# Moving four of the eight int8 scalings of a decoder layer's hidden rows from VectorE to GpSimd, and reading the scale row from PSUM

## The chip, the cores and the metric

One Trainium2 chip, eight cores. Each core computes two of the sixteen batches on its own and no core talks to another. The metric is device time in microseconds of the slowest core. Engines are named as the profile names them: PE (TensorE matmul; PEld its weight loads), DVE (VectorE), ACT (ScalarE), POOL (GpSimd), SP (SyncE, which here only issues DMAs).

## The reference

One layer: a trajectory attention over the last eight token differences, a cross attention with sixteen heads, and a feed-forward stage with quantised activations and weights. Each is added to its input and layer-normalised. The change lies almost wholly in the last stage:

```python
def act_quant(x):                     # per token
    scale = 127.0 / clip(max(abs(x), axis=-1), 1e-05)
    return clip(round(x * scale), -128, 127) / scale

h = bit_linear(x, w1)                 # (16, 256, 512) -> (16, 256, 2048)
h = depthwise_conv1d(h)               # three taps along the tokens, plus a bias
h = silu(h)
y = bit_linear(h, w2)                 # act_quant(h) @ weight_quant(w2).T
x = layernorm(x + y)
```

So for each token the greatest absolute value over all 2048 hidden values has to be known before the first of them can be scaled and rounded.

## The kernel before

The five instruction streams are written by hand, one list of calls for each engine, and run in the order of the lists; semaphores tie them together. The two batches of a core are number 0 and number 1 (`f`, `c`, `a` or `b` in the functions), and their work is interleaved.

The hidden values of a batch lie as 16 tiles of 128 hidden channels x 256 tokens, float32, in `work` (as `h[f]`). Channels are on the partitions and tokens in the free dimension. Four tiles make a group (`HG` = 4, `NGRP` = 4), so a group is 128x1024. For each batch the last stage runs so:

- `ffn_up` (PE, L1707) makes two tiles in one PSUM bank. `up_centre` (ACT, L801) writes the middle tap into `h`, `up_sides` (DVE, L1213, four instructions) adds the outer two. `silu` (ACT, L808) works on a group in place.
- `hid_max` (DVE, L1222) takes the greatest absolute value over the tiles, first of groups 0 to 2, then of group 3, into `parts`. `hid_maxT` (PE, L1716) transposes, `hid_scales` (DVE, L1229 to L1234) makes 127/max as a diagonal matrix, `diag_row` (PE, L1683) spreads it into a row of 256 scales on every partition in PSUM, and `hid_row` (ACT, shown as L618 `rows<-ps_f` or `rows<-ps_x`) copies that row into SBUF (`rows`, in the code `sc2[f]`).
- `hid_mult` multiplies a group by the row. The DVE version (L1240, `parts<-work,rows`) writes int8 at once. The POOL version (L536, `work<-work,rows`) writes float32 in place, and ACT has to turn that into int8. `POOL_GROUPS[f]` is the first group that POOL takes: 2 and 3 of batch 0, 3 of batch 1.
- `hid_wide` (ACT, L618) turns int8 into bfloat16 (`work<-parts`, one instruction a group) and, for a group of POOL, makes the int8 first (`parts<-work`, one more).
- `ffn_down` (PE, L1726) multiplies by `w2`: 8 matmuls a group, 4 for each half of the tokens, into `ps_f` for batch 0 and `ps_x` for batch 1. `last_sum`, `last_moments` (DVE, L1245, L1039 to L1044), `rstd_last` (POOL) and `last_norm` (ACT, L652) finish each half, and SP stores it.

The order of the lists matters here. DVE does `hid_max(1, 0)` after its two multiplications of batch 0. PE does `hid_maxT(1)` after `ffn_down(0, 1)`, and `diag_row(1)` after `ffn_down(0, 2)`. ACT does `hid_row(1)` after the last `hid_wide` of batch 0.

In the first stage, `weights_low(1)` (DVE, L1111) prepares what `traj_window(1)` (PE, L1471) needs, and `traj_out(0, t)` (DVE, L1123) evicts the trajectories of batch 0.

Of the kernel before, what the change touches and what calls it, by code (L numbers as in the profile page):

```python
# [23 lines left out]
P = 128  # L24
# [4 lines left out]
ALU = mybir.AluOpType  # L29
# [19 lines left out]
def decoder_layer(nc, x, xn, ctxT, G, WqT, bq, WkT, bk, WvT, bv, WpT, bp, w1T, cw, cb, w2T,  # L49
                  c_ident, c_identb, c_mask, c_band, c_row, c_sel, out):  # L50
    B, S, D = x.shape
# [8 lines left out]
    HG = 4  # L60
    NGRP = HT // HG
# [4 lines left out]
    with ExitStack() as ctx:  # L66
        def sb(name, shape, dt=F32):
            return ctx.enter_context(nc.sbuf_tensor(name, shape, dt))
# [4 lines left out]
        def sems(name):  # L73

            return [sem(f"{name}{b}") for b in range(B)]
# [14 lines left out]
        onesf = sb("onesf", [P, P])  # L90
# [74 lines left out]
        sc2 = [rows[:, b] for b in range(B)]  # L165
# [6 lines left out]
        diag = sb("diag", [P, B, TT, P])  # L172
# [6 lines left out]
        h = [w.rearrange("p (t s) -> p t s", t=HT) for w in hwords]  # L179
        hq = [w[:, 0:HT * S // 2].bitcast(BF16).rearrange("p (t s) -> p t s", t=HT) for w in hwords]  # L180
        h8 = [w.bitcast(I8).rearrange("p (t s) -> p t s", t=HT) for w in swords]
# [18 lines left out]
        ps_g = ps_o, ps_z  # L200
        ps_a = [ps_x, ps_f]
        ring = [ps_f[:, 0], ps_f[:, 1], ps_y[:, 0], ps_y[:, 1], ps_o[:], ps_z[:]]
        ps_c = [ps_f, ps_x]
# [33 lines left out]
        f_sc, f_h8, f_hq, f_dn, f_y = sems("f_sc"), sems("f_h8"), sems("f_hq"), sems("f_dn"), sems("f_y")  # L237
# [8 lines left out]
        AV_SCALE, AV_MWP, AV_BLEND, AV_SHIFT, AV_SUM, AV_COEF = 7, 9, 11, 13, 14, 16  # L246
        CV = 2 * TT + 4

        POOL_GROUPS = [NGRP - 2, NGRP - 1]
        K_IN, V_IN, OX_IN = 16 * 12, 16 * 8, 16 * 16  # L250

        def wait(eng, s, value):

            if value > 0:
                eng.wait_ge(s, value)
# [221 lines left out]
        def _(pool):  # L477
            ts, tt = pool.tensor_scalar, pool.tensor_tensor
# [22 lines left out]
            def rstd(dst, var, mv, shift, s, base):  # L501

                power(dst, var, 1).then_inc(s, 1)
                ts(shift, mv[:, :, 0], -1.0, None, ALU.mult).then_inc(s, 1)
                pool.wait_ge(s, base + 2)
                tt(shift, shift, dst, ALU.mult).then_inc(s, 1)  # L506

                pool.wait_ge(s, base + 3)
# [5 lines left out]
            def rstd_mid(c, t):  # L514
                pool.wait_ge(c_var[c], t + 1)
                o = slice(t, t + 1)
                rstd(sm2[:, c, 1, o], sm2[:, c, 0, o], mv2[:, c, o], sm2[:, c, 7, o], c_pow[c], 3 * t)

            def rstd_last(f, t):
                pool.wait_ge(f_var[f], t + 1)  # L520
                o = slice(t, t + 1)
                rstd(sm3[:, f, 1, o], sm3[:, f, 0, o], mv3[:, f, o], sm3[:, f, 2, o], f_pow[f], 3 * t)
# [8 lines left out]
            def hid_mult(f, grp):  # L531


                pool.wait_ge(f_sc[f], 1)
                v = h[f][:, HG * grp:HG * grp + HG]
                tt(v, v, sc2[f][:, None, :].to_broadcast([P, HG, S]), ALU.mult).then_inc(f_hm[f], 1)  # L536
# [67 lines left out]
            att_low(7)  # L604
            rstd_mid(1, 0)
            rstd_mid(1, 1)
            hid_mult(0, 2)
            hid_mult(0, 3)
            hid_mult(1, 3)
            rstd_last(0, 0)  # L610
            rstd_last(0, 1)
# [4 lines left out]
        def _(act):  # L616
            def copy(dst, src, scale=1.0):
                return act.activation(dst, src, ACT.Copy, scale=scale)  # L618
# [186 lines left out]
            def silu(c, grp):  # L805
                act.wait_ge(c_y[c], 4 * (grp + 1))
                v = h[c][:, HG * grp:HG * grp + HG]
                act.activation(v, v, ACT.Silu).then_inc(c_h[c], 1)  # L808

            def hid_row(f):  # L810
                act.wait_ge(f_row[f], 1)
                copy(sc2[f], ps_c[f][:, 1, 0:S]).then_inc(f_sc[f], 1)

            def hid_wide(f, grp):

                g = slice(HG * grp, HG * grp + HG)

                act.wait_ge(f_h8[f], min(grp + 1, POOL_GROUPS[f]))
                if grp >= POOL_GROUPS[f]:
                    n = grp - POOL_GROUPS[f] + 1  # L820
                    act.wait_ge(f_hm[f], n)
                    copy(h8[f][:, g], h[f][:, g]).then_inc(f_hr[f], 1)
                    act.wait_ge(f_hr[f], n)
                copy(hq[f][:, g], h8[f][:, g]).then_inc(f_hq[f], 1)
# [155 lines left out]
            silu(1, 0)  # L980
            silu(1, 1)
            silu(1, 2)
            silu(1, 3)
            hid_wide(0, 0)
            hid_wide(0, 1)
            hid_wide(0, 2)
            hid_wide(0, 3)
# [11 lines left out]
        def _(dve):  # L999
            ts, tt, stt = dve.tensor_scalar, dve.tensor_tensor, dve.scalar_tensor_tensor  # L1000
# [107 lines left out]
            def weights_low(a):  # L1108
                dve.wait_ge(a_hi[a], 3)
                for t in range(TT):  # L1110
                    last = stt(wts[a][:, 1, t], ex[a][:, t], sm[:, a, 12, t:t + 1], wts[a][:, 0, t], ALU.mult,  # L1111
                               ALU.subtract)
                last.then_inc(a_lo[a], 1)

            def window_low(a):
                dve.wait_ge(a_hi[a], 4)
                tt(bw[a][:, 1], ps_a[a][:, 1].rearrange("p (g s) -> p g s", g=GTL), bw[a][:, 0], ALU.subtract
                   ).then_inc(a_lo[a], 1)

            def traj_out(a, t):  # L1120
                dve.wait_ge(a_g[a], AG_ROW)
                dve.wait_ge(a_pe[a], 5 + t)
                stt(dtm[a][:, t], ps_a[a][:, t], sm[:, a, 15, t:t + 1], xin[:, a, t], ALU.mult, ALU.add  # L1123
                    ).then_inc(a_y[a], 1)
# [79 lines left out]
            def up_sides(c, j):  # L1204

                dve.wait_ge(c_u[c], j + 1)
                bank = ps_up[c][j % len(ps_up[c])]
                for tap in (0, 2):
                    for i in range(2):
                        ht = 2 * j + i  # L1210
                        src = bank[:, i * S:i * S + S - 1] if tap == 0 else bank[:, i * S + 1:i * S + S]
                        dst = h[c][:, ht, 1:S] if tap == 0 else h[c][:, ht, 0:S - 1]
                        last = stt(dst, src, taps[:, ht, tap:tap + 1], dst, ALU.mult, ALU.add)  # L1213
                    last.then_inc(c_y[c], 1)
                    if tap == 0:
                        dve.wait_ge(c_y[c], 2 * j + 1)
# [20 lines left out]
            def hid_mult(f, grp):  # L1237
                dve.wait_ge(f_sc[f], 1)
                g = slice(HG * grp, HG * grp + HG)
                tt(h8[f][:, g], h[f][:, g], sc2[f][:, None, :].to_broadcast([P, HG, S]), ALU.mult  # L1240
                   ).then_inc(f_h8[f], 1)

            def last_sum(f, t):
                dve.wait_ge(f_dn[f], t + 1)
                stt(x2[:, f, t], ps_c[f][:, t], inv2[:, f, t:t + 1], x2[:, f, t], ALU.mult, ALU.add  # L1245
                    ).then_inc(f_y[f], 1)
# [56 lines left out]
            own_low(0)  # L1303
            weights_low(0)
            window_low(0)
            traj_out(0, 0)
            weights_low(1)
            traj_out(0, 1)
            traj_moments(0)
            window_low(1)  # L1310
# [100 lines left out]
            up_sides(1, 5)  # L1411
            up_sides(1, 6)
            up_sides(1, 7)
            hid_mult(0, 0)
            hid_mult(0, 1)
            hid_max(1, 0)
            hid_max(1, 1)
            hid_scales(1)
            hid_mult(1, 0)
            hid_mult(1, 1)  # L1420
            hid_mult(1, 2)
            last_sum(0, 0)
            last_sum(0, 1)
            last_moments(0, 0)
# [7 lines left out]
        def _(pe):  # L1432
            mm = pe.matmul
# [245 lines left out]
            def diag_row(f):  # L1679

                pe.wait_ge(f_dg[f], 1)
                for t in range(TT):
                    last = mm(ps_c[f][:, 1, t * P:(t + 1) * P], onesf[:], diag[:, f, t], start=True, stop=True)  # L1683
                last.then_inc(f_row[f], 1)

            def x_transposed(c, part):
# [9 lines left out]
            def ffn_up(c, j):  # L1696
                banks = ps_up[c]
                if j == 0:
                    pe.wait_ge(c_xqT[c], 2)
                    pe.wait_ge(prep_q, 4)  # L1700

                wait(pe, c_y[c], 2 * (j - len(banks) + 1))
                for i in range(2):
                    ht = 2 * j + i
                    for kt in range(DT):
                        for part in range(2):
                            last = mm(banks[j % len(banks)][:, i * S:(i + 1) * S], w1[:, kt, ht * P:(ht + 1) * P],  # L1707
                                      xqT[c][:, part, kt], start=(kt, part) == (0, 0), stop=(kt, part) == (DT - 1, 1))
                last.then_inc(c_up[c], 1)

            def hid_maxT(f):
                pe.wait_ge(f_mx[f], 2)
                for t in range(TT):
                    for half in range(2):
                        o = (2 * t + half) * P
                        last = pe.transpose(ps_c[f][:, 0, o:o + P], hm[f][:, half, t * P:(t + 1) * P], ident[:])  # L1716
                last.then_inc(f_mt[f], 1)
# [153 lines left out]
            ffn_up(1, 1)  # L1871
            ffn_up(1, 2)
            ffn_up(1, 3)
            hid_maxT(0)
            ffn_up(1, 4)
            ffn_up(1, 5)
            ffn_up(1, 6)
            ffn_up(1, 7)
# [56 lines left out]
```

## Time and profile before

| | |
|---|---|
| time, median of 2 runs | 249.98 us (240.63 and 259.33) |
| profiled execution | 242.36 us |
| span of its slowest core (core 0) | 240.6 us |
| spans of the eight cores | 232.0 to 240.6 us |
| PE busy (matmul) | 181.1 us, 75% of the span |
| PE busy (weight load) | 109.0 us, 45% |
| DVE busy | 161.2 us, 67% |
| ACT busy | 145.9 us, 61% |
| POOL busy | 50.9 us, 21% |

The span goes from the first to the last instruction of a core; 1.8 us of the execution's time lie outside it. Shares of a whole span say little here, since each stage has another bound. In the last 50 us, DMA moves nearly nothing until the output is stored.

### The profile page before, as it was taken

How to read it: one execution, taken by the hardware profiler on the slowest of the kernel's cores; microseconds unless marked ns; L12 is line 12 of the kernel's file. 1: busy time of each engine (PE TensorE's matmuls, PEld its weight loads, DVE VectorE, ACT ScalarE, POOL GpSimd, SP SyncE). 2: the span in 40 equal slices, each digit the busy share in tenths (PEclk: the TensorE clock that was granted, in tenths of full speed). 3: DMA queues.
4: the chain of work that ended last, by engine and by line, in shares of the span. 5: the costliest groups of instructions: out<-in, count | busy, mean ns of one | idle time of the engine just before them, and what ended most of it. 6: DMA issues, size and time to landing. Idle time of an engine off the chain costs nothing.

```text
span 240.6 us, 3656 instructions; the slowest of 8 cores (232.0 to 240.6 us)
## 1 busy us (share of the span) xinstructions
PE 181.1 (75%) x1358; PEld 109.0 (45%) x1358; DVE 161.2 (67%) x289; ACT 145.9 (61%) x210; POOL 50.9 (21%) x68
## 2 busy tenths in 40 slices
PE   0338289999999999999849995398956978087570
PEld 0225163664357745655424542264635866033230
DVE  0497617187246785887734558727799999996972
ACT  2461857729947875688453737738199545790462
POOL 0222391825100033102000022200400001600532
PEclk9999869999999999999975599569999999559996
DMA  4899329269674997796741220131000000000012
GB/s 115 242 315 302 113 63 310 94 197 268 65 94 127 240 150 77 108 324 150 210 82 19 70 105 4 22 49 16 3 0 0 3 0 1 0 0 3 0 68 106
DMA packets 52504, 24.76 MB, mean 103 GB/s; under 512 B 43331, under 2 KB 44931, under 8 KB 51846
## 3 DMA queue, kind: packets, MB, share of 16 engines
q1 hardware_dynamic: 52486, 24.53, 43.2%
q8 instruction: 11, 0.18, 0.3%
q14 instruction: 7, 0.06, 0.1%
HBM read 19.80 MB, written 2.10 MB: 91 GB/s over the span
## 4 chain that ended last, share of the span: by engine, by line
PE 39%; DVE 25%; SPq 14%; ACT 8%; DMA 7%; issue 5%; POOL 1%; DVEq 0%; ACTq 0%; POOLq 0%
DVE work L1213 8%; SPq L374 7%; DVE parts L1222 6%; SPq L380 5%; DMA ctxb<-in_ctxT 4%; PE ps_f L1707 4%; DMA rawb<-in_w2T 3%; PE ps_f L1673 3%; DVE parts L1240 2%; PE ps_y L1512 2%; PE ps_x L1451 2%; PE ps_f L1512 2%; PE ps_x L1673 2%; PE ps_f L1525 2%; PE ps_f L1451 2%
## 5 line engine op out<-in xcount | busy, mean ns | idle before, releaser
L482 POOL TENSOR_TENSOR sm<-sm,halves 128x1 f32<-128x1 f32 (+1 forms) x14 | 9.6, 689 | 73.3 <-DVE sm L1044 60.1
L1707 PE MATMUL ps_f<-ctxb,w 128*128 128x256 f16 x128 | 16.9, 296 | 4.8 <-DVE work L1213 3.6
L1159 DVE TENSOR_REDUCE nmax<-ps_x 128x2 f32<-128x512 f32 (+1 forms) x24 | 15.7, 685 | 4.7 <-PE ps_x L1588 3.8
L1213 DVE SCALAR_TENSOR_TENSOR work<-ps_f,taps,work 128x255 f32<-128x255 f32 x32 | 13.8, 477 | 7.3 <-ACT work L801 6.9
L646 ACT ACTIVATE q8a<-rawb,wsc 128x2048 int8<-128x2048 f32 x8 | 16.0, 1998 | 3.8 <-DVE wsc L1027 3.2
L628 ACT ACTIVATE w<-rawb 128x2048 int8<-128x2048 f32 x8 | 15.2, 1904 | 4.1 <-DMA rawb<-in_w2T 4.1
L536 POOL TENSOR_TENSOR work<-work,rows 128x1024 f32<-128x1024 f32 x3 | 8.1, 2700 | 43.1 <-ACT rows L618 43.1
L1707 PEld LDWEIGHTS ps_f<-ctxb,w 128*128 128x128 fp8e4 x128 | 13.2, 106 | 8.7 <-DVE work L1213 4.5
L1726 PE MATMUL ps_f<-w,work 128*128 128x512 fp8e4 x32 | 9.5, 459 | 8.1 <-ACT work L618 8.1
L1171 DVE RECIPROCAL qkn<-ps_o 128x256 f32<-128x256 f32 x8 | 14.1, 1756 | 1.4 <-PE ps_o L1654 1.3
L1222 DVE TENSOR_REDUCE parts<-work 128x256 f32<-128x3072 f32 (+1 forms) x4 | 14.6, 3679 | 0.0
L801 ACT ACTIVATE work<-ps_f,cbc,taps 128x256 f32<-128x256 f32 x16 | 8.1, 559 | 10.0 <-PE ps_f L1707 9.9
L1015 DVE TENSOR_SCALAR w<-q8a 128x2048 fp8e4<-128x2048 int8 x8 | 9.6, 1223 | 2.8 <-ACT q8a L646 2.7
L754 ACT ACTIVATE qkn<-ps_y 128x512 f32<-128x512 f32 x12 | 7.0, 592 | 6.6 <-PE ps_y L1624 4.4
L618 ACT ACTIVATE work<-parts 128x1024 bf16<-128x1024 int8 x8 | 8.5, 1056 | 3.8 <-DVE parts L1240 3.5
L652 ACT ACTIVATE xin<-xin,sm 128x512 f32<-128x512 f32 x8 | 6.4, 811 | 7.1 <-POOL sm L506 7.1
L528 POOL TENSOR_TENSOR parts<-qkn,parts 128x256 f16<-128x256 f32 x8 | 5.3, 672 | 24.5 <-ACT parts L618 24.4
L754 ACT ACTIVATE pt<-ps_y 128x512 f32<-128x512 f32 x12 | 7.0, 592 | 4.6 <-PE ps_y L1624 3.9
L1707 PE MATMUL ps_x<-ctxb,w 128*128 128x256 f16 x64 | 7.3, 273 | 3.2 <-ACT ctxb L618 2.2
L567 POOL TENSOR_TENSOR wp<-rawb,wp 128x2048 f16<-128x2048 f32 x1 | 4.1, 4063 | 25.9 <-ACT wp L618 25.9
L1726 PEld LDWEIGHTS ps_f<-w,work 128*128 128x128 bf16 x32 | 3.6, 114 | 12.9 <-ACT work L618 8.3
L808 ACT ACTIVATE work<-work 128x1024 f32<-128x1024 f32 x8 | 8.2, 1058 | 1.8 <-DVE work L1213 1.7
(272 smaller groups left out, 468.3 us busy)
## 6 DMA issues: line engine op xcount, KB each, us to landing
rawb<-in_w1T SPq DMA_DIRECT2D x5, 1024.0 KB, 8.8
rawb<-in_w2T SPq DMA_DIRECT2D x5, 1024.0 KB, 8.8
work<-qkn SPq DMA_DIRECT2D x24, 64.0 KB, 3.4
xin<-in_x SPq DMA_DIRECT2D x2, 512.0 KB, 9.4
work<-in_xn SPq DMA_DIRECT2D x2, 512.0 KB, 10.1
ctxb<-in_ctxT SPq DMA_DIRECT2D x2, 512.0 KB, 9.7
rawb<-in_WvT SPq DMA_DIRECT2D x1, 1024.0 KB, 12.8
rawb<-in_WkT SPq DMA_DIRECT2D x1, 1024.0 KB, 16.1
```

Of the source, the lines that this page charges most:

```text
L374: sp.dma_start(vx[i::8, b], vsrc[i]).then_inc(v_in[b], 16)
L380: sp.dma_start(dst[32 * r:32 * r + 32, :, 32 * c:32 * c + 32], src[32 * c:32 * c + 32, part].rearrange("p g t i -> p g (t i)")).then_inc(l ...
L628: act.activation(own, raw[k % RAW], ACT.Abs, accum_out=msum[:, 4 * two + i:4 * two + i + 1]).then_inc(prep_sum, 1)
L646: act.activation(q8[m % 2], raw[k % RAW], ACT.Identity, scale=wsc[:, s:s + 1]).then_inc(prep_q8, 1)
L754: act.activation(pt[u % 2][:, s], ps_y[:, (3 * u + s) % 2], ACT.Exp, scale=HEAD_SCALE).then_inc(d_e, 1)
L1159: dve.tensor_reduce(dst, ps_x[:, (3 * u + s) % 2].rearrange("p (g k) -> p g k", g=heads), AX.X, ALU.max).then_inc(d_mx, 1)
L1171: dve.reciprocal(on[u % 2], ps_o[:, S:2 * S]).then_inc(d_ri, 1)
L1213: last = stt(dst, src, taps[:, ht, tap:tap + 1], dst, ALU.mult, ALU.add)
L1222: dve.tensor_reduce(hm[c][:, half], h[c][:, groups].rearrange("p t s -> p s t"), AX.X, ALU.max, apply_absolute_value=True).then_inc(f_mx[c ...
L1673: last = mm(ps_c[c][:, t], ox[:, c, kt, l, t * P:(t + 1) * P], wp[:, r, kt], start=(kt, i) == (0, 0), stop=False)
L1707: last = mm(banks[j % len(banks)][:, i * S:(i + 1) * S], w1[:, kt, ht * P:(ht + 1) * P], xqT[c][:, part, kt], start=(kt, part) == (0, 0), ...
L1726: last = mm(ps_c[f][:, t], hq[f][:, ht, t * P:(t + 1) * P], w2[:, ht], start=ht == 0, stop=ht == HT - 1)
```

## The change

- POOL multiplies all four groups of batch 0 (before: two) and groups 2 and 3 of batch 1 (before: group 3). DVE keeps groups 0 and 1 of batch 1.
- The row of scales is made in another PSUM tensor (`ps_g[f]`, that is `ps_o` or `ps_z`, in place of a half of `ps_f` or `ps_x`). DVE's multiplication reads the row there; POOL goes on reading the copy in SBUF. DVE still waits for that copy.
- `weights_low(1)` on DVE comes ahead of `traj_out(0, 0)`.
- `hid_maxT(0)` on PE comes behind `ffn_up(1, 4)`.
- `hid_wide(0, 0)` on ACT comes ahead of `silu(1, 3)`.

```diff
-        POOL_GROUPS = [NGRP - 2, NGRP - 1]
+        POOL_GROUPS = [0, NGRP - 2]
...
             rstd_mid(1, 1)
+            hid_mult(0, 0)
+            hid_mult(0, 1)
             hid_mult(0, 2)
             hid_mult(0, 3)
+            hid_mult(1, 2)
             hid_mult(1, 3)
...
             def hid_row(f):
                 act.wait_ge(f_row[f], 1)
-                copy(sc2[f], ps_c[f][:, 1, 0:S]).then_inc(f_sc[f], 1)
+                copy(sc2[f], ps_g[f][:, 0:S]).then_inc(f_sc[f], 1)
...
-                act.wait_ge(f_h8[f], min(grp + 1, POOL_GROUPS[f]))
+                wait(act, f_h8[f], min(grp + 1, POOL_GROUPS[f]))
...
             silu(1, 2)
+            hid_wide(0, 0)
             silu(1, 3)
-            hid_wide(0, 0)
             hid_wide(0, 1)
...
-                tt(h8[f][:, g], h[f][:, g], sc2[f][:, None, :].to_broadcast([P, HG, S]), ALU.mult
+                tt(h8[f][:, g], h[f][:, g], ps_g[f][:, None, 0:S].to_broadcast([P, HG, S]), ALU.mult
                    ).then_inc(f_h8[f], 1)
...
             window_low(0)
+            weights_low(1)
             traj_out(0, 0)
-            weights_low(1)
             traj_out(0, 1)
...
             up_sides(1, 7)
-            hid_mult(0, 0)
-            hid_mult(0, 1)
             hid_max(1, 0)
             hid_max(1, 1)
             hid_scales(1)
             hid_mult(1, 0)
             hid_mult(1, 1)
-            hid_mult(1, 2)
             last_sum(0, 0)
...
-                    last = mm(ps_c[f][:, 1, t * P:(t + 1) * P], onesf[:], diag[:, f, t], start=True, stop=True)
+                    last = mm(ps_g[f][:, t * P:(t + 1) * P], onesf[:], diag[:, f, t], start=True, stop=True)
...
             ffn_up(1, 3)
+            ffn_up(1, 4)
             hid_maxT(0)
-            ffn_up(1, 4)
             ffn_up(1, 5)
```

The lines of the changed kernel behind the first edit of a list are numbered up to 3 higher. DVE in the last stage, before, from the scales of batch 0 on (L1213 is `up_sides(1, ...)`, L1240 `hid_mult`, L1222 `hid_max`):

```order
L1234 TENSOR_SCALAR diag<-ident,sm 128x128 x2
L1213 SCALAR_TENSOR_TENSOR work<-ps_x,taps,work 128x255 x8
L1213 SCALAR_TENSOR_TENSOR work<-ps_y,taps,work 128x255 x8
L1240 TENSOR_TENSOR parts<-work,rows 128x1024 x2
L1222 TENSOR_REDUCE parts<-work 128x256 x2
L1229 TENSOR_REDUCE sm<-ps_x 128x2
L1230 TENSOR_SCALAR sm<-sm 128x2
L1231 TENSOR_SCALAR inv<-sm,wsc 128x2
L1232 RECIPROCAL sm<-sm 128x2
L1234 TENSOR_SCALAR diag<-ident,sm 128x128 x2
L1240 TENSOR_TENSOR parts<-work,rows 128x1024 x3
L1245 SCALAR_TENSOR_TENSOR xin<-ps_f,inv,xin 128x512 x2
```

The same place of DVE after the change:

```order
L1237 TENSOR_SCALAR diag<-ident,sm 128x128 x2
L1216 SCALAR_TENSOR_TENSOR work<-ps_x,taps,work 128x255 x8
L1216 SCALAR_TENSOR_TENSOR work<-ps_y,taps,work 128x255 x8
L1225 TENSOR_REDUCE parts<-work 128x256 x2
L1232 TENSOR_REDUCE sm<-ps_x 128x2
L1233 TENSOR_SCALAR sm<-sm 128x2
L1234 TENSOR_SCALAR inv<-sm,wsc 128x2
L1235 RECIPROCAL sm<-sm 128x2
L1237 TENSOR_SCALAR diag<-ident,sm 128x128 x2
L1243 TENSOR_TENSOR parts<-work,ps_z 128x1024 x2
L1248 SCALAR_TENSOR_TENSOR xin<-ps_f,inv,xin 128x512 x2
```

The two multiplications ahead of the maximum are gone, and two stand where three stood; their second operand is now in `ps_z`.

ACT in the last stage, after the change, from the copy of batch 0's row on (L811 is `silu`, L621 the copies of `hid_row` and `hid_wide`):

```order
L621 ACTIVATE rows<-ps_o 128x256
L804 ACTIVATE work<-ps_y,cbc,taps 128x256 x2
L811 ACTIVATE work<-work 128x1024 x3
L621 ACTIVATE parts<-work 128x1024
L621 ACTIVATE work<-parts 128x1024
L811 ACTIVATE work<-work 128x1024
L621 ACTIVATE parts<-work 128x1024
...
L621 ACTIVATE rows<-ps_z 128x256
L621 ACTIVATE work<-parts 128x1024 x2
L621 ACTIVATE parts<-work 128x1024
L621 ACTIVATE work<-parts 128x1024
L621 ACTIVATE parts<-work 128x1024
```

Two copies now stand ahead of the last `silu`, each group of batch 0 has two copies, and batch 1 has six where it had five.

PE around the maxima of batch 0, the difference between the two (`-` before, `+` after; L1716 is `hid_maxT`, L1683 `diag_row`):

```order
 L1707 MATMUL ps_y<-ctxb,w 128x256 x32
+L1707 MATMUL ps_x<-ctxb,w 128x256 x16
 L1716 MATMUL ps_f<-ident,parts 128x128 x4
-L1707 MATMUL ps_x<-ctxb,w 128x256 x32
+L1707 MATMUL ps_x<-ctxb,w 128x256 x16
 L1707 MATMUL ps_y<-ctxb,w 128x256 x32
-L1683 MATMUL ps_f<-diag,onesf 128x128 x2
+L1683 MATMUL ps_o<-diag,onesf 128x128 x2
```

One `ffn_up` of 16 matmuls has moved ahead of the four transposes, and the row is written to `ps_o`.

## Rows read from the trace of the kernel before

**Rows 1.** The chain that ended last: start us, us, engine, written tile, line.

```profile
211.27 7.25 DVE parts L1222 x2
...
218.57 0.67 PE ps_x L1716 x4
...
222.23 4.52 DVE parts L1240 x2
...
227.88 4.50 PE ps_x L1726 x20
232.41 0.76 DVE xin L1245
```

**Rows 2.** The timeline, batch 0's multiplications: start us, us, engine, line, operation, out<-in.

```profile
195.67 3.67 PE L1707 MATMUL ps_x<-ctxb,w 128*128 128x256 f16 x32 [1.03 <-DVE work L1213]
...
200.60 0.68 DVE L1229 TENSOR_REDUCE sm<-ps_f 128x2 f32<-128x512 f32 x1
...
203.84 4.67 POOL L536 TENSOR_TENSOR work<-work,rows 128x1024 f32<-128x1024 f32 x2 [29.30 <-ACT rows L618]
204.49 2.95 ACT L808 ACTIVATE work<-work 128x1024 f32<-128x1024 f32 x3
...
209.01 2.35 DVE L1240 TENSOR_TENSOR parts<-work,rows 128x1024 int8<-128x1024 f32 x2
```

**Rows 3.** The timeline, batch 1's multiplications and ACT's copies.

```profile
222.23 5.64 DVE L1240 TENSOR_TENSOR parts<-work,rows 128x1024 int8<-128x1024 f32 x3 [1.22 <-ACT rows L618]
222.27 3.38 POOL L536 TENSOR_TENSOR work<-work,rows 128x1024 f32<-128x1024 f32 x1 [13.76 <-ACT rows L618]
...
228.87 1.04 ACT L618 ACTIVATE parts<-work 128x1024 int8<-128x1024 f32 x1
...
229.94 1.06 ACT L618 ACTIVATE work<-parts 128x1024 bf16<-128x1024 int8 x1
```

**Rows 4.** Instructions on tile `rows`: duration ns least/median/most, first and last start.

```profile
L1240 DVE TENSOR_TENSOR parts<-work,rows x5: 1211/1217/3367, 209.0 to 226.7; 128x1024 int8<-128x1024 f32 x5
L536 POOL TENSOR_TENSOR work<-work,rows x3: 2357/2361/3382, 203.8 to 222.3; 128x1024 f32<-128x1024 f32 x3
```

**Rows 5.** The timeline, DVE beside long POOL instructions in earlier stages.

```profile
17.52 2.12 POOL L574 TENSOR_TENSOR parts<-ctxb,parts 128x1024 f16<-128x1024 f32 x1
...
17.60 1.23 DVE L1054 TENSOR_TENSOR work<-ps_x,work 128x1024 f16<-128x1024 f32 x1 [0.18 <-ACT work L618]
18.74 0.92 DVE L1061 TENSOR_SCALAR sm<-sm 128x2 f32<-128x2 f32 x1
...
50.24 1.29 DVE L1039 BATCH_NORM_STATS2 st<-work 128x6 f32<-128x512 f32 x2
...
57.98 2.13 POOL L574 TENSOR_TENSOR parts<-ctxb,parts 128x1024 f16<-128x1024 f32 x1 [2.32 <-ACT parts L618]
...
59.26 1.29 DVE L1039 BATCH_NORM_STATS2 st<-work 128x6 f32<-128x512 f32 x2
```

**Rows 6.** PE in windows of 1 us: width, busy us (instructions), granted clock, DMA share, GB/s.

```profile
204.00:205.00 1.00, 0.00 (x0) 1.00 0.00 0
...
206.00:207.00 1.00, 0.00 (x0) 0.50 0.00 0
...
211.00:212.00 1.00, 0.64 (x2) 0.50 0.00 0
...
216.00:217.00 1.00, 1.00 (x6) 1.00 0.00 0
```

**Rows 7.** The timeline, around `traj_out(0, 0)` and `weights_low(1)` in the first stage.

```profile
43.85 0.91 ACT L618 ACTIVATE work<-work,sm 128x256 f16<-128x256 f32 x2
...
47.80 0.75 DVE L1123 SCALAR_TENSOR_TENSOR work<-ps_x,sm,xin 128x512 f32<-128x512 f32 x1 [3.59 <-POOL sm L498]
...
48.46 0.87 DVE L1111 SCALAR_TENSOR_TENSOR work<-work,sm 128x256 f16<-128x256 f32 x2
...
49.46 0.75 DVE L1123 SCALAR_TENSOR_TENSOR work<-ps_x,sm,xin 128x512 f32<-128x512 f32 x1
```

## The prediction

> **What bounds the kernel now.** I read the chain that ended last first, from its end. Its last 30 us are one string through DVE: the maximum of batch 1 from 211.27 to 218.5, the transposes, scales and row of batch 1 until 222.2, DVE's three multiplications (two of them on the chain, 4.52 us), one copy of ACT, 20 matmuls from 227.88, and from 232.41 the closing sums, statistics and normalisation [rows 1]. So what ends the kernel is when DVE may begin the maximum of batch 1, and how long it takes from the scale row to the last `ffn_down(1, 3)`. Then I read the timeline of both places. In the first, DVE multiplies two groups of batch 0 for 2.35 us (209.01 to 211.36) right ahead of the maximum, which needs nothing from them; POOL had begun its two at 203.84 and was done at 208.5 [rows 2]. In the second, POOL's instruction lasts 3.38 us and DVE's three last 5.64 [rows 3], though the least of each are 2.36 and 1.21 us [rows 4]. The rows fit an exclusive turn: DVE 1.21, then POOL 2.36 while DVE waits, then DVE's second, which with its wait lasts 3.37 (the most in [rows 4]: 1.0 to 2.2 us of waiting and 1.21 of work, by either end), and then DVE's third.
>
> **The change part by part.**
>
> *DVE's multiplications of batch 0 go.* The maximum starts at 209.01 in place of 211.27 [rows 1, 2]: 2.26 us earlier. Its input, `silu` of groups 0 to 2, is done at 207.44 before [rows 2], about 208.05 after (next part), so nothing else holds it. The second part of the maximum, at about 214.5, needs `silu(1, 3)`.
>
> *`hid_maxT(0)` behind `ffn_up(1, 4)`.* `ffn_up(1, 4)` waits for `up_sides(1, 0)` and starts at 195.67 either way [rows 2]. The four transposes (0.67 us for the same four in batch 1 [rows 1]) now lie between it and the next `ffn_up`, so PE's last `ffn_up` and `diag_row(0)` come about 0.6 us later, and POOL starts at 204.45, not 203.84. DVE reads the transposed maxima at 200.60 [rows 2] and they are there by 198.2 (195.67, one of two `ffn_up` in 3.67, and 0.67), so DVE loses nothing. If that cover were gone the cost would be up to 0.67 us.
>
> *POOL takes four groups of batch 0.* 4 x 2.36 [rows 4] from 204.45: done at 206.8, 209.2, 211.5 and 213.9. ACT's list: three `silu` until 208.05, the two copies of group 0 until 210.2 (1.04 + 1.06, with gaps 2.13 a pair [rows 3]), `silu(1, 3)` until 211.3, then pairs that end at 213.4, 215.5 and 217.7. `silu(1, 3)` is 1.1 us later than before but 3 us ahead of its use at 214.5. ACT, not POOL, sets the pace, and is free before the row of batch 1 comes at 219.5.
>
> *What the maximum meets.* From 209.0 to 213.9 DVE's reduction runs beside POOL's multiplications, which it never did before. No row shows a large reduction from SBUF beside POOL. The nearest is two BATCH_NORM_STATS2 from SBUF in 1.29 us beside a POOL instruction that lasted until 60.11 [rows 5]: they started at 59.26 without waiting and took as long as two of them at 50.24 with POOL idle. I take the reduction at its old 7.25 us. The other bound: a TENSOR_SCALAR on 128x2 took 0.92 us and ended when POOL did (17.52 + 2.12 = 19.64) [rows 5], so some DVE instructions with one SBUF input do wait for POOL. If the reduction were of that kind it would wait for POOL's instructions in flight: start at 211.5, its second part behind POOL's fourth, done at 221.2 in place of 216.3, 4.9 us. The Trainium skill, SBUF — State Buffer, section "Who interferes with whom", says that on this chip a reduction never contends with GpSimd, while a tensor_scalar can; by it the 4.9 us are excluded and the sum below stands. The same section's rule for two-input instructions agrees with the turns in [rows 3].
>
> *The row of batch 1.* Everything between the maximum and DVE's restart took 222.23 - 218.52 = 3.7 us [rows 1] and keeps its order: `hid_maxT(1)` at 216.3 stands behind `ffn_down(0, 0)` and `(0, 1)`, which begin at 210.3 and 213.7 and end before 216.3 unless the clock stays low for all of the second. `diag_row(1)` stands behind `ffn_down(0, 2)`, as before. So DVE restarts at 219.97.
>
> *DVE's two multiplications of batch 1, row from PSUM.* No row has this instruction. Bounds: 1.21 (both inputs in SBUF, undisturbed) and 3.37 (disturbed) [rows 4]. The nearest row is the 128x1024 TENSOR_TENSOR with one input in PSUM and one in SBUF: 1.23 us, begun 0.08 us after a POOL instruction that ran twice as long [rows 5]. I take 1.2, so DVE ends at 221.2 and 222.35. POOL, likewise undisturbed, ends its two at 222.35 and 224.7.
>
> *ACT and PE behind them.* ACT: group 0 from 221.2 to 222.3, group 1 to 223.4, two pairs of 2.13 to 227.7. PE: first matmul at 222.35; a matmul took 4.50/20 = 0.225 us [rows 1]; four groups back to back make the 28th at 228.65, and by ACT's pace (227.7, then four matmuls, 0.9) it is 228.6. PE and ACT are level here: making one faster alone gains nothing. Before, the 28th ended at 232.4 [rows 1]. So the tail from the row on shortens from 10.2 to 8.7 us, **1.5 us** beside the 2.26: **3.75 us** in all. DVE's closing sums of batch 0 (before 223 to 226) and POOL's after 224.7 fall into the wait for PE; behind 228.65 the chain of 232.41 to the end repeats itself.
>
> *Early stage.* `weights_low(1)` needs ACT's rows that end at 44.76, and DVE idles 3.59 us before 47.80; its 0.87 us fit there. But DVE's next step, `traj_out(0, 1)` at 49.46, started 0.13 us after `weights_low(1)` ended, when PE's sum was there [rows 7]; it stays. I count 0 (at most 0.1).
>
> **The sum.** 242.36 - 2.26 - 1.5 = 238.6 us, against the profiled execution. The two timed runs lie at 240.63 and 259.33, 18.7 us apart; the profiled one is near the lower. The same 3.75 us off the lower run gives 236.9, off the median 249.98 gives 246.2.
>
> **The rivals.**
>
> 1. *The reduction waits for POOL.* For it: the TENSOR_SCALAR above; against it: the statistics. 4.9 - 3.75 = 1.1 us lost, 243.5. If DVE gets the turn first at 209.2 and POOL's last two wait until 216.4, ACT's row copy of batch 1 comes behind the last pair of batch 0, at 223.2 in place of 219.5, and the end is about 242.
> 2. *The row in PSUM doesn't end the turns.* Then DVE, POOL, DVE, POOL take 219.97 to 221.2, 223.5, 224.7 and 227.1; ACT ends at 230.0, the 28th matmul at 230.9, and the gain is 1.5: 240.9. Against it are the 1.23 us above and `up_sides`, whose input from PSUM ran beside POOL's two at 2.36 each.
> 3. *POOL is the wrong engine.* It is twice as slow as DVE (2.36 against 1.21 [rows 4]), and each group of its costs ACT a second copy. At the disturbed 3.38 each [rows 4], POOL's second group would be ready at 226.7, ACT done at 228.9, the 28th matmul at 229.8: 239.8. The Trainium skill, GPSIMD Engine Reference, section "Engine selection", says to put elementwise work on VectorE, GpSimd being about two times slower; the ratio agrees. It costs time here only if POOL is late, and by the undisturbed rows it is 0.8 us early (224.7 against 225.5).
> 4. *PE's clock, the one that ends slower.* PE was idle from 204 on, and the granted clock fell, from 1.00 at 204 (2.4 GHz) to 0.50 at 206 (1.2 GHz); PE resumed at 211.36 and the clock was back at 1.00 at 216 [rows 6]. After the change PE resumes at 210.3, and between `ffn_down(0, 0)` at low clock (8 x 0.45 until 213.9) and the next, ready at 213.4, there is no gap, but by only 0.5 us. If the clock stayed low for batch 1's 32 matmuls at 0.45, the 32nd would end at 222.35 + 14.4 = 236.75 and the last sum start then, not at 234.29: 244.8. If batch 0's third and fourth group ran low too, the row and PE would come another 3 us later: 247.8. It turns the sign once 17 of the 28 matmuls run low (17 x 0.225 = 3.8). Against it: before, the clock was back at 1.00 by 216 [rows 6], and the 20 matmuls from 227.88 ran at 0.225 [rows 1] although PE had waited for ACT right ahead of them.
>
> **How the numbers follow.** The forecast 0.66 (its own range 237.3 to 240.0), rival 1 0.10, rival 2 0.07, rival 3 0.07, rival 4 0.10. The range must also hold how the timed runs lie around the profiled one, which no term explains: it goes from 235.5 (a little below 236.9) to 247.0 (past 246.2, and all rivals but the worst of the fourth). A measurement of this kernel tells about 2%, 4.8 us, from no change. My sum is 1.6%, so most of the forecast and rivals 1 to 3 fall within 2%; the slowest core's work ahead of the last stage varies by more than the missing 1.1 us between cores (spans 232.0 to 240.6), which gives faster by over 2% 0.25. Slower by over 2% needs the worst of rival 4 or something unseen: 0.06. Within 2%: 0.69.
>
> **What would show it.** In the profile after: the L1225 pair at 7.2 to 7.3 us and starting right behind `up_sides(1, 7)` (longer: rival 1); DVE's L1243 at 1.2 each and all six of POOL's L536-like rows at 2.36 (longer: rivals 2, 3); the time from DVE's restart to the last sum of batch 1 at 8.7 us; PE at 0.225 us a matmul in batch 1's `ffn_down` (0.45: rival 4). The prediction is wrong if the maximum starts late because `silu` is late, or if ACT, with two copies for six groups, falls behind and delays the row of batch 1.

## The result

The changed kernel's median is 240.74 us (28 runs, 233.19 to 250.29), that of the kernel before 243.77 us (26 runs, 239.3 to 259.33). The ratio is 0.968, with a 95% interval from 0.962 to 0.974: faster by 2.6 to 3.8%. The forecast was 238.6 us and a gain of 3.75 us or 1.6%, with 0.69 on "within 2%" and 0.25 on "faster by over 2%". Its range, 235.5 to 247.0, holds the median, but it is so wide that it holds the median of before as well. The medians differ by 3.0 us, or 1.2%. The profiled execution took 238.95 us, 3.4 less than before (242.36): its slowest core came to the last stage 0.3 us later than that of before.

The ratio says more than the medians because it compares only executions that count as fast, of the changed kernel two of the 28 (233.19 and 233.92 us). Which of before it took is not on record, but the twelve within 1.5% of its shortest have a median of 241.4 us, and 233.6 over 241.4 is 0.967. In the later runs the kernel before also had executions of 235.89 and 236.55 us, and against these 233.19 is 1.1 and 1.4% less. So most of what the 3.2% holds beyond the medians' 1.2% is a matter of which executions are compared, and no stage has to account for it.

Three groups change engine, and not four as the title says: groups 0 and 1 of batch 0 and group 2 of batch 1, here called (0, 0), (0, 1) and (1, 2). DVE's multiplications go from five to two.

A measure is needed that the stages ahead don't blur: within the profiled execution of before, the last `up_sides` starts between 200.1 and 208.6 us, by the core. I take for each core the time from the start of the last `up_sides` instruction to the start of the first closing sum of batch 1 (`last_sum(1, 0)`), and call it **the last stage**. On core 0 of the kernel before it is 208.6 to 232.4, 23.8 us, and between 23.8 and 23.9 on all eight cores. After the change it is 20.1 to 20.2 on all eight: **3.7 us less**. These are the two ends on the slowest core after the change (DVE instructions by tile, with least/median/most ns, then first and last start):

```profile
L1216 DVE SCALAR_TENSOR_TENSOR work<-ps_y,taps,work x16: 471/474/484, 197.5 to 208.9; 128x255 f32<-128x255 f32 x16
...
L1248 DVE SCALAR_TENSOR_TENSOR xin<-ps_x,inv,xin x2: 741/746/750, 229.0 to 230.8; 128x512 f32<-128x512 f32 x2
```

### The profile page after: what moved, and what is told of

It is laid out like the page before. It is cut to its first block, busy times and chain, and to the rows that moved or that the text cites. A ratio compares the mean times of both kernels' runs of the same rounds, so it can differ in the third digit from the quotient of the medians.

```text
span 237.2 us, 3658 instructions; the slowest of 8 cores (227.0 to 237.2 us)
## 1 busy us (share of the span) xinstructions
PE 178.7 (75%) x1358; PEld 108.6 (46%) x1358; DVE 157.1 (66%) x286; ACT 148.7 (63%) x213; POOL 57.4 (24%) x71
## 4 chain that ended last, share of the span: by engine, by line
PE 39%; DVE 22%; SPq 14%; DMA 9%; ACT 8%; issue 6%; POOL 1%; DVEq 0%; ACTq 0%; POOLq 0%
DVE work L1216 8%; SPq L374 7%; DMA ctxb<-in_ctxT 5%; DVE parts L1225 5%; SPq L380 4%; PE ps_f L1707 4%; DMA rawb<-in_w2T 4%; PE ps_x L1726 3%; PE ps_y L1512 2%; PE ps_f L1673 2%; PE ps_x L1673 2%; PE ps_f L1512 2%; PE ps_f L1525 2%; PE ps_x L1451 2%; PE ps_f L1451 2%
## 5 line engine op out<-in xcount | busy, mean ns | idle before, releaser
L536 POOL TENSOR_TENSOR work<-work,rows 128x1024 f32<-128x1024 f32 x6 | 14.0, 2369 | 36.3 <-ACT rows L621 36.3
L1225 DVE TENSOR_REDUCE parts<-work 128x256 f32<-128x3072 f32 (+1 forms) x4 | 14.7, 3715 | 0.0
L1726 PE MATMUL ps_f<-w,work 128*128 128x512 fp8e4 x32 | 8.8, 430 | 6.3 <-ACT work L621 6.3
L621 ACT ACTIVATE work<-parts 128x1024 bf16<-128x1024 int8 x8 | 8.5, 1057 | 1.5 <-DVE parts L1243 1.3
L1451 PE MATMUL ps_x<-guide,work 128*128 128x256 f16 x24 | 5.1, 405 | 5.4 <-DVE work L1057 5.4
L1451 PE MATMUL ps_f<-guide,work 128*128 128x256 f16 x24 | 4.4, 370 | 5.5 <-DVE work L1057 5.5
```

The source lines that it names most:

```text
L1225: dve.tensor_reduce(hm[c][:, half], h[c][:, groups].rearrange("p t s -> p s t"), AX.X, ALU.max, apply_absolute_value=True).then_inc(f_mx[c ...
L1451: last = mm(ps_a[a][:, 0, t * NG:(t + 1) * NG], dTs[a][:, l, kt, t * P:(t + 1) * P], gt[:, r, kt], start=(kt, i) == (0, 0), stop=(kt, i) = ...
L1726: last = mm(ps_c[f][:, t], hq[f][:, ht, t * P:(t + 1) * P], w2[:, ht], start=ht == 0, stop=ht == HT - 1)
```

## The profile after

The chain that ended last, from its last 30 us, against [rows 1] (start us, us, engine, written tile, line):

```profile
208.51 0.87 DVE work L1216 x2
209.39 1.84 DVE parts L1225
211.23 3.50 issue
214.73 1.97 DVE parts L1225
216.74 0.67 PE ps_x L1716 x4
...
219.97 0.39 ACT rows L621
220.39 1.23 DVE parts L1243
221.65 1.06 ACT work L621
222.76 6.25 PE ps_x L1726 x28
229.03 0.76 DVE xin L1248
```

The maximum (L1225) follows `up_sides` directly; the 3.50 us of "issue" lie inside its first, long instruction. It ends at 216.70. In [rows 1] 20 matmuls stood on the chain behind DVE's multiplications; now 28 do, right behind the first copy.

The timeline of the same core, POOL, DVE and ACT around both rows of scales, against [rows 2] and [rows 3]:

```profile
186.90 7.32 DVE L1225 TENSOR_REDUCE parts<-work 128x256 f32<-128x3072 f32 x2
...
204.58 9.34 POOL L536 TENSOR_TENSOR work<-work,rows 128x1024 f32<-128x1024 f32 x4 [29.73 <-ACT rows L621]
205.23 2.95 ACT L811 ACTIVATE work<-work 128x1024 f32<-128x1024 f32 x3
...
208.07 1.06 ACT L621 ACTIVATE parts<-work 128x1024 int8<-128x1024 f32 x1
...
209.30 7.38 DVE L1225 TENSOR_REDUCE parts<-work 128x256 f32<-128x3072 f32 x2
...
210.27 4.99 PE L1726 MATMUL ps_f<-w,work 128*128 128x512 fp8e4 x16 [6.26 <-ACT work L621]
...
216.21 1.06 ACT L621 ACTIVATE work<-parts 128x1024 bf16<-128x1024 int8 x1
...
220.39 2.35 DVE L1243 TENSOR_TENSOR parts<-work,ps_z 128x1024 int8<-128x1024 f32 x2 [1.22 <-ACT rows L621]
220.44 4.68 POOL L536 TENSOR_TENSOR work<-work,rows 128x1024 f32<-128x1024 f32 x2 [6.52 <-ACT rows L621]
...
222.76 7.10 PE L1726 MATMUL ps_x<-w,work 128*128 128x512 fp8e4 x32 [1.09 <-ACT work L621]
```

POOL's four last 9.34 us, 2.34 each, through the whole of which DVE works. The maximum beside them lasts 7.38 us; the same two in batch 0, with POOL idle, last 7.32 in the timeline of this core. Behind the second row DVE and POOL run together, 1.18 and 2.34 us an instruction, where [rows 3] had 5.64 for three and 3.38 for one. The tile `rows` says the same of all six of POOL's, against [rows 4]:

```profile
L536 POOL TENSOR_TENSOR work<-work,rows x6: 2359/2369/2382, 204.6 to 222.7; 128x1024 f32<-128x1024 f32 x6
```

## The experiments

There are twelve runs. The diffs are against the kernel after the change, unless one says "before". Each result is the last stage by the measure above, over eight cores, and its times where they tell something.

**1. The change again, twice, and its early part alone.** No diff for the first two; the third is the kernel before with this:

```diff
             window_low(0)
+            weights_low(1)
             traj_out(0, 0)
-            weights_low(1)
```

> The changed kernel once more, to see how large its gain is. Theory A (all of the gain lies in the last stage): from the last up_sides to the last closing sum of batch 1 a core takes 20.1 us on every core where it took 23.8, and the time falls by 3.7 us, a ratio near 0.984; what the first measurement had beyond that is spread of the work ahead, and the ratio comes nearer to 0.984. Theory B (the change also shortened something ahead of the last stage): the ratio stays near 0.968 and the cores reach the last up_sides some 3 to 4 us earlier than before.

> The kernel before with only the swap of weights_low(1) ahead of traj_out(0, 0). Theory A: no change, ratio 1.00, last stage 23.8 us. Theory B, if this swap is what shortened the part ahead: faster by about 3.9 us, ratio 0.984.

> The changed kernel once more, timed. Theory A (the gain is the 3.7 us of the last stage, whatever the spread of the work ahead does to single comparisons): last stage 20.1 us on all cores, and the lower quarter of all core spans 3.5 us below that of the kernel before. Theory B (a second gain of about 4 us lies ahead of the last stage): core spans 7 us lower.

The last stage was 20.1 to 20.2 us in both repeats and 23.8 to 23.9 with the early part alone. From the first normalisation of batch 0 (ACT, `x<-work`) to the first scores it is 20.2 or 20.3 us on all eight cores of before and after, and on the six cores of the early part alone whose mean clock was above 0.9, so nothing was gained there. That stretch begins behind the swap of `weights_low(1)`. The stretch around the swap, from ACT's last `work<-work,sm` ahead of it (43.85 in [rows 7]) to that normalisation, is 9.6 us on all eight cores of before and after and on the same six. Behind the scores the cores of one execution differ: from the normalisation to the first `up_sides` of batch 0 they take 99.7 to 107.9 us before and 99.5 to 107.1 after, and from there to the last `up_sides` 47.2 to 47.5 in both. The early part alone was timed at a ratio of 1.06 (1.039 to 1.081). It sets executions of 251.2 and 253.66 us against three of before of 236.55 to 239.76, while its stages are those of before. So I compared the spans of all cores in all runs instead of the slowest core of each. The lower quarter lies at 228.7 us for the first repeat (64 spans) and 232.1 for before beside it (88), and at 229.3 (48) and 232.7 (88) for the second. That is 3.4 us both times: theory A. Theory B would have needed 7. For the early part alone it is 231.8 (64), 0.3 from before.

**2. Only the row in PSUM, from before.**

```diff
-                copy(sc2[f], ps_c[f][:, 1, 0:S]).then_inc(f_sc[f], 1)
+                copy(sc2[f], ps_g[f][:, 0:S]).then_inc(f_sc[f], 1)
...
-                tt(h8[f][:, g], h[f][:, g], sc2[f][:, None, :].to_broadcast([P, HG, S]), ALU.mult
+                tt(h8[f][:, g], h[f][:, g], ps_g[f][:, None, 0:S].to_broadcast([P, HG, S]), ALU.mult
...
-                    last = mm(ps_c[f][:, 1, t * P:(t + 1) * P], onesf[:], diag[:, f, t], start=True, stop=True)
+                    last = mm(ps_g[f][:, t * P:(t + 1) * P], onesf[:], diag[:, f, t], start=True, stop=True)
```

> The kernel before with only the row made in another PSUM bank and read there by DVE's multiplications; the groups stay as they were. Theory A: DVE's three multiplications of batch 1 last 3.6 us in place of 5.64, POOL's one 2.36 in place of 3.38, and from the last up_sides to the last closing sum it is 22.3 us (1.5 less than 23.8). Rival (the row in PSUM does not end the turns): 5.6 us and 23.8 us.

22.2 to 22.3 us: 1.5 less than before, as theory A has it. Its timeline behind the second row, on core 6:

```profile
230.89 3.48 DVE L1240 TENSOR_TENSOR parts<-work,ps_z 128x1024 int8<-128x1024 f32 x3 [1.22 <-ACT rows L618]
...
230.93 2.35 POOL L536 TENSOR_TENSOR work<-work,rows 128x1024 f32<-128x1024 f32 x1 [13.76 <-ACT rows L618]
```

With the same work in both, against [rows 3]: 3.48 for 5.64, 2.35 for 3.38.

**3. Two groups of batch 0 back on DVE.**

```diff
-        POOL_GROUPS = [0, NGRP - 2]
+        POOL_GROUPS = [NGRP - 2, NGRP - 2]
...
-            hid_mult(0, 0)
-            hid_mult(0, 1)
             hid_mult(0, 2)
...
             up_sides(1, 7)
+            hid_mult(0, 0)
+            hid_mult(0, 1)
             hid_max(1, 0)
```

> The changed kernel with groups 0 and 1 of batch 0 back on DVE, ahead of the maximum of batch 1; POOL keeps two groups of each batch. Theory A: the maximum starts 2.3 us later, and the last stage takes 20.1 + 2.3 = 22.4 us. Rival (POOL's length hides the shift, or beside POOL the maximum had been slowed): less than 1 us lost, 21 us.

22.2 to 22.3 us, 2.1 to 2.2 lost; the reduction then lasts 7.26 to 7.28 beside an idle POOL, where the change has 7.36 to 7.39. The two parts, 2.2 and 1.5, make up the whole 3.7. That leaves nothing for the group of batch 1 that moved, (1, 2): experiment 6 tests it.

**4. The row read from SBUF again.**

```diff
-                tt(h8[f][:, g], h[f][:, g], ps_g[f][:, None, 0:S].to_broadcast([P, HG, S]), ALU.mult
+                tt(h8[f][:, g], h[f][:, g], sc2[f][:, None, :].to_broadcast([P, HG, S]), ALU.mult
```

> The changed kernel with DVE's multiplications reading the row from its copy in SBUF again (the row is still made in the other PSUM bank). Theory (with two inputs in SBUF, DVE and POOL take turns): DVE 1.2, POOL 2.4, DVE 1.2, POOL 2.4 us one after the other, so that DVE's pair lasts 4.7 us in place of 2.35 and POOL's pair 7.1 in place of 4.7; ACT ends 2.4 us later, and the last stage takes 22.5 us in place of 20.1. Rival (the gain of the tail came from moving a group, not from where the row lies): 20.1 to 20.6 us.

22.2 to 22.3 us, and the turns are back:

```profile
221.81 4.51 DVE L1243 TENSOR_TENSOR parts<-work,rows 128x1024 int8<-128x1024 f32 x2 [1.22 <-ACT rows L621]
...
221.86 6.69 POOL L536 TENSOR_TENSOR work<-work,rows 128x1024 f32<-128x1024 f32 x2 [6.51 <-ACT rows L621]
...
227.47 5.97 PE L1726 MATMUL ps_x<-w,work 128*128 128x512 fp8e4 x24 [1.39 <-ACT work L621]
...
232.62 0.75 DVE L1248 SCALAR_TENSOR_TENSOR xin<-ps_x,inv,xin 128x512 f32<-128x512 f32 x1 [2.96 <-PE ps_x L1726]
```

DVE 4.51 and POOL 6.69 where the change has 2.35 and 4.68. So 2.1 to 2.2 us of the changed kernel's 3.7 hang on one operand, more than the 1.5 of experiment 2. Behind the turns ACT now has six copies and not five, and PE's last 24 matmuls, which wait for them, take 5.97 us where they took 5.35 before. The gain that is left, 1.5 us, is what rival 2 gave for this case. With the row in SBUF, the move of group (1, 2) costs some 0.6 us: from DVE's restart to the last sum it is 10.8 us here and was 10.2 before.

**5. Both moved calls back, then each alone.**

```diff
-            hid_wide(0, 0)
             silu(1, 3)
+            hid_wide(0, 0)
...
-            ffn_up(1, 4)
             hid_maxT(0)
+            ffn_up(1, 4)
```

> The changed kernel with hid_maxT(0) ahead of ffn_up(1, 4) and silu(1, 3) ahead of hid_wide(0, 0) again. Theory (both moves are hidden behind DVE): the scale row of batch 0 comes 0.6 us earlier, and the last stage stays at 20.1 us, plus or minus 0.1. Rival (the moves were needed for the gain): 20.6 us or more.

This missed: 20.9 to 22.1 us. The move that I had called hidden was worth 0.8 to 2.0. So I split the two (the first alone puts back `silu`, the second alone `hid_maxT`):

> The changed kernel with silu(1, 3) ahead of hid_wide(0, 0) again, and nothing else. Theory (PE meets the first two groups of batch 0 at low clock and must be through with them before it can transpose the maxima of batch 1, so ACT's first copies must not wait for silu): ffn_down(0, 0) starts about 2 us later relative to the maximum, the transposes wait for PE, and the last stage takes 21 to 22 us. Rival (it was the place of hid_maxT(0) that mattered when both were put back): 20.1.

> The changed kernel with hid_maxT(0) ahead of ffn_up(1, 4) again, and nothing else. Theory: hidden behind DVE, POOL starts 0.5 us earlier and the last stage stays at 20.1 us. Rival: 21 us or more.

With `silu` back: 21.0 to 21.8 us. With `hid_maxT` back: 20.1 on all eight. Core 1 of the kernel with `silu` back, timeline of ACT, PE and DVE:

```profile
208.76 1.06 ACT L811 ACTIVATE work<-work 128x1024 f32<-128x1024 f32 x1 [1.25 <-DVE work L1216]
209.73 1.04 ACT L621 ACTIVATE parts<-work 128x1024 int8<-128x1024 f32 x1
...
211.91 5.97 PE L1726 MATMUL ps_f<-w,work 128*128 128x512 fp8e4 x16 [8.57 <-ACT work L621]
217.72 0.60 PE L1716 MATMUL ps_x<-ident,parts 128*128 128x128 f32 x4
...
218.35 0.69 DVE L1232 TENSOR_REDUCE sm<-ps_x 128x2 f32<-128x512 f32 x1 [2.34 <-PE ps_x L1716]
```

ACT idles 1.25 us for `silu`'s input, and its first copies come only then. PE starts its first 16 matmuls of `ffn_down` at 211.91, 3.3 us after the maximum began; in the change it is 1.0. They run at low clock first, and `hid_maxT(1)` stands behind them: DVE waits 2.34 us for it, not 0.75. PE in windows of 1 us, the same core (width, busy, granted clock, DMA share, GB/s):

```profile
207.00:208.00 1.00, 0.00 (x0) 0.50 0.00 0
...
215.00:216.00 1.00, 1.00 (x4) 0.50 0.00 0
216.00:217.00 1.00, 1.00 (x4) 0.65 0.00 0
217.00:218.00 1.00, 1.00 (x8) 1.00 0.00 0
```

Four matmuls a us at 0.50, the lower level of 1.2 GHz. The cores differ in when the clock came back: the 16 matmuls last 5.2 to 6.1 us, DVE waits 1.60 to 2.47, and what this wait is above 0.75 is, within 0.1 us, what the last stage is above 20.1 (21.0 to 21.8) on each of the eight. The late start alone would have cost nothing, by an estimate: the second eight wait for ACT's second pair until 213.9, and at 0.223 us each they would end at 215.7, before the maximum does at 216.0.

With the calls as changed DVE waits 0.75 us on all eight cores. On core 6 the 16 matmuls end at 215.3, well before the maximum at 216.7. But the room is not large: on cores 2, 3, 5 and 7 they last 6.4 to 6.6 us and end with the maximum. Core 5 of the change:

```profile
207.10 7.39 DVE L1225 TENSOR_REDUCE parts<-work 128x256 f32<-128x3072 f32 x2
208.07 6.58 PE L1726 MATMUL ps_f<-w,work 128*128 128x512 fp8e4 x16 [6.26 <-ACT work L621]
...
215.24 0.69 DVE L1232 TENSOR_REDUCE sm<-ps_x 128x2 f32<-128x512 f32 x1 [0.75 <-PE ps_x L1716]
```

**6. Three groups of batch 1 on DVE.**

```diff
-        POOL_GROUPS = [0, NGRP - 2]
+        POOL_GROUPS = [0, NGRP - 1]
...
-            hid_mult(1, 2)
             hid_mult(1, 3)
...
             hid_mult(1, 1)
+            hid_mult(1, 2)
             last_sum(0, 0)
```

> The changed kernel with group 2 of batch 1 on DVE again, so that DVE has three and POOL one and ACT five copies in place of six. Theory (behind the row PE's matmuls are the bound and ACT's copies stand 0.3 us above them): DVE's three last 3.6 us, PE runs its 32 matmuls without a gap, and the last stage takes 19.8 us in place of 20.1. Rival (ACT's second copies are the bound): 1 us faster, 19.1. Second rival (moving the group to POOL was itself a gain): 20.5 or more.

20.0 to 20.1 us, no change: neither the 0.3 of my theory nor either rival. Its 32 matmuls last 7.08 us from 221.77, those of the change 7.10 from 222.76. So PE alone bounds the stretch behind the row in both, and the second copy of a group costs nothing there. It follows too that moving group (1, 2) to POOL gained nothing: the tail's 1.5 us come from the operand, and the maximum's 2.2 us from the two groups of batch 0.

**7. DVE starts without waiting for ACT's copy of the row.** PE writes batch 1's row a second time, for ACT, into `ps_y`. (The Trainium skill, PSUM — Partial Sum Buffer, section "PSUM bank collisions raise a hardware error", says that two engines, VectorE and ScalarE among them, must not access one PSUM bank at the same time on the same partitions, reads included; no run here shows that, and the second row keeps to it.)

```diff
-                for t in range(TT):
-                    last = mm(ps_g[f][:, t * P:(t + 1) * P], onesf[:], diag[:, f, t], start=True, stop=True)
-                last.then_inc(f_row[f], 1)
+                for row in ([ps_g[f], ps_y[:, 0]] if f else [ps_g[f]]):
+                    for t in range(TT):
+                        last = mm(row[:, t * P:(t + 1) * P], onesf[:], diag[:, f, t], start=True, stop=True)
+                    last.then_inc(f_row[f], 1)
...
-                act.wait_ge(f_row[f], 1)
-                copy(sc2[f], ps_g[f][:, 0:S]).then_inc(f_sc[f], 1)
+                act.wait_ge(f_row[f], 1 + f)
+                copy(sc2[f], (ps_y[:, 0] if f else ps_g[f])[:, 0:S]).then_inc(f_sc[f], 1)
...
             def hid_mult(f, grp):
-                dve.wait_ge(f_sc[f], 1)
+                dve.wait_ge(f_row[f], 1)
```

> The changed kernel, with PE writing the row of batch 1 a second time into a free bank for ACT's copy, and DVE waiting for PE's row alone instead of ACT's copy. Theory (the wait for the copy is on the path): DVE starts its multiplications 0.45 us earlier, ACT and PE follow, and the last stage takes 19.7 us in place of 20.1. Rival (POOL's or PE's share behind it takes the time back): 20.1.

20.0 to 20.1 us, at most 0.1 gained, so the rival. DVE does start after 0.80 us of idle time, not 1.22, but POOL, which needs the copy, starts 0.9 us behind it, and ACT waits for POOL's second group:

```profile
218.74 2.35 DVE L1243 TENSOR_TENSOR parts<-work,ps_z 128x1024 int8<-128x1024 f32 x2 [0.80 <-PE ps_z L1684]
...
219.64 4.68 POOL L536 TENSOR_TENSOR work<-work,rows 128x1024 f32<-128x1024 f32 x2 [6.99 <-ACT rows L621]
...
224.42 1.06 ACT L621 ACTIVATE parts<-work 128x1024 int8<-128x1024 f32 x1 [0.17 <-POOL work L536]
```

**8. Both of the last two**, which takes that wait away:

> The second row for batch 1 together with three groups of batch 1 on DVE. Alone the first gave 20.0 us and the second 20.1 us for the last stage (the changed kernel: 20.1). Theory (PE's 32 matmuls bound the stretch behind the row; with the second row alone POOL's late pair took 0.3 us of the 0.4 back, and with one group on POOL that cannot be): DVE starts 0.4 us earlier, PE runs without a gap, 19.7 us. Rival (something else behind the row holds the end): 20.0.

19.6 to 19.7 us on all cores, as expected, from two edits that gave at most 0.1 alone.

```profile
220.10 3.48 DVE L1242 TENSOR_TENSOR parts<-work,ps_z 128x1024 int8<-128x1024 f32 x3 [0.80 <-PE ps_z L1684]
...
222.47 7.08 PE L1727 MATMUL ps_x<-w,work 128*128 128x512 fp8e4 x32 [0.23 <-ACT work L620]
```

PE runs without a gap from 0.23 us after its last work of batch 0. The times lean the same way (median 237.61 us; beside it the change 239.56, before 241.87), but 0.4 us is far below what they can tell; the last stage shows it.

## Why the prediction was right, and where it was not

- *The maximum 2.26 us earlier*: right. It follows `up_sides` at once, and undoing it costs 2.1 to 2.2 us (experiment 3).
- *The reduction beside POOL at its old length*: 7.38 us for 7.25 or 7.32 without. Rival 1's 4.9 us are excluded. The Trainium skill, SBUF — State Buffer, section "Who interferes with whom", has the rule that on this chip a reduction doesn't contend with GpSimd; this trace agrees within 0.1 us.
- *From the maximum to DVE's restart, 3.7 us*: right, 216.70 to 220.39.
- *The tail from the row on, 1.5 us*: predicted 10.2 to 8.7, measured from DVE's restart at 220.39 to the sum at 229.03: 8.64. Experiments 2 and 4 show the operand in PSUM as its cause from both sides, 1.5 and 2.2 us. Rival 2 is out, and its price was right: with the row back in SBUF the gain is 1.5 us.
- *Rival 3, POOL late*: out by 2.34 us an instruction. But experiment 7 shows how near it is: a start 0.9 us later is enough.
- *"PE and ACT are level here: making one faster alone gains nothing"*: borne out for ACT, as one copy fewer gained nothing (experiment 6). The 0.3 us that the expectation of experiment 6 put on ACT's copies were not there: PE is the bound. The 28 matmuls took 6.25 us, 0.223 each, not 0.225.
- *Rival 4, the clock*: it had the right place and did not come about. PE resumed 0.97 us behind the maximum's start (the working had 1.3), and its 16 matmuls took 4.9 to 6.6 us, by the core. That no core lost time by it was close: on four of the eight these matmuls end only as the maximum does. What I failed to see is how much hangs on the copies ahead of `silu(1, 3)`, which let PE get through its low-clock matmuls in time. The working assumed an early start of PE but never priced that edit, and the expectation of experiment 5 called it hidden; it is worth 0.9 to 1.7 us alone.
- *Group (1, 2) to POOL*: the working gives it no price of its own, and it has none (experiment 6).
- *Early stage 0*: right (experiment 1). One thing in it was missed: `weights_low(1)` has two inputs in SBUF, and where it stands now a long instruction of POOL runs until 47.21, so the pair took 1.97 us, not 0.87 [rows 7]. It looks like the turns of [rows 3]; no run tests it apart. DVE was idle there anyway.
- *The sum, 3.75 us*: 3.7 measured in the last stage. That the profiled execution came within 0.4 us of 238.6 is in part luck, as its slowest core could have come to the last stage earlier or later. **What failed is the last step, from the sum to the chances**: "within 2%" had 0.69, and the ratio says 3.2%. The last stage supports 1.5% and the medians give 1.2%. The working had no term for what lies between a core's own gain and the ratio, and here that is some 1.7 to 2%, as much as the gain itself.

```profile
43.13 4.08 POOL L567 TENSOR_TENSOR wq<-rawb,wq 128x2048 f16<-128x2048 f32 x1 [5.04 <-ACT wq L621]
...
45.92 1.97 DVE L1114 SCALAR_TENSOR_TENSOR work<-work,sm 128x256 f16<-128x256 f32 x2 [0.59 <-ACT work L621]
...
49.10 0.75 DVE L1126 SCALAR_TENSOR_TENSOR work<-ps_x,sm,xin 128x512 f32<-128x512 f32 x1 [1.21 <-POOL sm L498]
```

These are rows of POOL and DVE in the early stage after the change (core 6); DVE still idles 1.21 us before `traj_out(0, 0)`.

## What to carry to other kernels

If VectorE and GpSimd share elementwise work, look at what each instruction reads: two SBUF inputs on VectorE made the two engines take turns, and moving one small operand to PSUM gave both their full speed. When an engine's queue holds a step that others wait for behind work that may run at low clock, start that work as early as its inputs allow, even ahead of something that seems as urgent. Where the work ahead scatters more than the gain, measure the changed stage itself on all cores.

## What was unexpected of the hardware

The wait for low-clock matmuls: the same edit cost 0.9 us on some cores and 1.7 us on others of one execution, by when the clock rose from 0.50 to 1.00, and nothing once PE started them 2.3 us earlier, although they took anything from 4.9 to 6.6 us. And a large reduction that reads SBUF with a stride ran beside 9.34 us of GpSimd work at 0.1 us more, while two short instructions with two inputs in SBUF, begun while GpSimd was at work, went from 0.87 to 1.97 us.
